# Packed query and key heads in an attention and mixture-of-experts kernel, and each chunk's results made and stored by halves of the features

## The edit

Two heads now share a strip of 32 partitions, so queries and keys take 256 columns each in place of 512: `project_qk` has two products per group in place of four. The queries are copied once; the keys are copied twice by ScalarE, each time scaled per partition by a column of zeros and ones (`halves`) that keeps one of the two heads. The scores of an image are eight products of 228 columns in place of sixteen of 114; the transposed scores stay sixteen of 114. The latents' copies `cdh` and `cdl` are doubled, and the values of a group are projected an iteration later. The zero padding of the weights, which GpSimd set, goes.

The order of the work changes too. VectorE's routing steps for the first four images move ahead of `maxima_out`, one image earlier for most; the normalised tokens of groups 2 and 3 for the experts come one image later. The last normalisation's scales (images 8 to 15) go from VectorE to GpSimd. GpSimd makes each expert's low weights in three pieces. In the embedding some steps are reordered and the patch products of two tiles are split in two. At the end of a chunk, a semaphore after the last expert's products of the first half of the features lets ScalarE copy that half while the second half's products run; the transposes, the additions and the stores go by halves of the features, each store with 512 B runs where they were 1,024 B.

The diff's core (declarations, renamed semaphores and the reordering in the embedding are left out):

```diff
 NB = 4
-AW = 3 * C + 2 * NB * 128
+AW = 5 * C
 AQ = 3 * C
-AK = AQ + NB * 128
+AK = AQ + C
...
+        def by_strips(w, at, a):
+            return w[:, at:at + C].rearrange("p (t i a d) -> p t i a d", t=2, i=NB, a=2)[:, :, :, a, :]
+        def in_order(x, a):
+            return x.rearrange("p (t a i d) -> p t a i d", t=2, a=2, i=NB)[:, :, a, :, :]
...
         def qk_bank(s):
...
-            return qk[G_ % 2][:, s // 2, 2 * (s % 2):2 * (s % 2) + 2, :]
+            return (proj_a, proj_b)[s]
...
-        CHAINS = ((1, 3), (3, 6), (Z_COL[2], Z_COL[3]), (Z_COL[3], Z_COL[4] + 1), (H_COL[9], Z_COL[5] + 1),
-                  (0, 4), (H_COL[12], NCOL), (4, 8))
-        THIRD = (5, 7)
+        CHAINS = ((1, 3), (Z_COL[1], Z_COL[1] + 1), (3, 5), (Z_COL[2], Z_COL[3]), (5, 6), (Z_COL[3], Z_COL[4] + 1),
+                  (H_COL[9], Z_COL[5] + 1), (0, 4), (H_COL[12], NCOL), (4, 8), (8, NI))
+        PATCH = (0, 2, 4)
+        THIRD = (7, 9, 10)
...
             def chunk_out(c):
-                sp.wait_ge(res_ready, 2 * c + 2)
-                for a, b in ((0, 96), (96, T)):
-                    sp.dma_start(out.rearrange("(c i) t n -> t c i n", i=4)[a:b, c:c + 1, :, :],
-                                 res[a:b, :, :].unsqueeze(1)).then_inc(out_sent, 16)
+                for k in range(2):
+                    cols = slice(k * 128, (k + 1) * 128)
+                    sp.wait_ge(res_ready, 2 * c + k + 1)
+                    sp.dma_start(out.rearrange("(c i) t n -> t c i n", i=4)[:, c, :, cols],
+                                 res[:, :, cols]).then_inc(out_sent, 16)
             for n in range(2, NE * NC):
                 c, e = n // NE, n % NE
...
-            def qk_out(g, s):
-                act.wait_ge(qk_ps, 4 * g + s + 1)
+                after(act, v_ps, g - 1)
+                act.copy(cdh[g % 2][:, :, :], two_tiles(proj_a)).then_inc(cdh_ready, 1)
+            def keys_out(g):
+                act.wait_ge(qk_ps, 2 * g + 2)
                 after(act, st_ps, 2 * g - 2)
-                act.copy(qk_tiles(g, s), two_tiles(qk_bank(s))).then_inc(qk_act, 1)
+                if g == 0:
+                    act.wait_ge(halves_set, 2)
+                for a in range(2):
+                    act.activation(head_keys[g % 2][:, a, :, :], two_tiles(qk_bank(1)), ACT.Identity,
+                                   scale=halves[:, a:a + 1]).then_inc(keys_ready, 1)
...
+                dve.wait_ge(qk_ps, 2 * g + 1)
                 after(dve, st_ps, 2 * g - 2)
-                dve.tensor_copy(qk_tiles(g, s), two_tiles(qk_bank(s))).then_inc(qk_dve, 1)
+                dve.tensor_copy(queries[g % 2][:, :, :], two_tiles(qk_bank(0))).then_inc(queries_ready, 1)
...
-            def third_norm(first, n):
-                third_aggregates(first, n)
-                rsqrt(T, slice(first, first + n), mv3, rstd3, offset3, nt3)
-                dve.sem_inc(ln3_ready, 1)
...
             tokens_in(1)
             token_moments(3, 6)
-            seeds(2)
-            qk_out(0, 1)
+            seeds(3)
+            low_latents(0)
             embedded(3)
-            qk_out(0, 3)
+            queries_out(0)
...
...
                 else:
                     p = (n + 2) // 2
                     if p < G:
-                        qk_out(p, 3)
+                        queries_out(p)
...
+                if n == 10:
+                    distances(0)
+                if n == 11:
+                    in_zone(0)
+                if n == 12:
+                    largest(0, 8)
+                if n == 13:
+                    largest(0, 9)
+                if n == 14:
+                    combined(0)
                 if n + 1 < NI:
                     maxima_out(n + 1)
                 divide(n - 1)
                 if n % 2 == 1:
-                    p = (n + 3) // 2
-                    if p < G:
-                        qk_out(p, 1)
-                    if n in (7, 11, 13):
-                        x2_low((0, 2, 3)[(7, 11, 13).index(n)])
+                    if n in (7, 13):
+                        x2_low(0 if n == 7 else 2)
                 else:
                     p = (n + 4) // 2
                     if p < G:
                         low_x(p)
                 if n in (5, 9):
                     third_aggregates(n - 5, 4)
-                    seeds(5 if n == 5 else 7)
+                    seeds(7 if n == 5 else 9)
                 if n == 6:
                     for t in (4, 5):
                         tokens_in(t)
                     token_moments(12, NI)
-                    seeds(6)
-                if n == 10:
+                    seeds(8)
+                if n == 9:
                     dve.wait_ge(descend_set, NE)
                     logits(0)
-                if n == 11:
-                    distances(0)
                 if n == 12:
-                    in_zone(0)
-                    largest(0, 8)
-                if n == 13:
-                    largest(0, 9)
+                    dve.wait_ge(scales_ready, 10)
+                    x2_norm(2)
                 if n == 14:
-                    combined(0)
+                    x2_norm(3)
+            x2_low(3)
...
             def results(c):
-                dve.wait_ge(o_ps, c + 1)
                 after(dve, out_sent, 32 * c)
-                for half, ps in enumerate((proj_b, psY)):
-                    dve.tensor_tensor(res[:, 2 * half:2 * half + 2, :],
-                                      h[:, 4 * c + 2 * half:4 * c + 2 * half + 2, :],
-                                      ps[0:T, :].rearrange("p (i n) -> p i n", i=2), ALU.add).then_inc(res_ready, 1)
+                for k, ps in enumerate((proj_b, psY)):
+                    cols = slice(k * 128, (k + 1) * 128)
+                    dve.wait_ge(o_ps, 2 * c + k + 1)
+                    dve.tensor_tensor(res[:, :, cols], h[:, 4 * c:4 * c + 4, cols],
+                                      ps[0:T, :].rearrange("p (i n) -> p i n", i=4), ALU.add).then_inc(res_ready, 1)
...
                     third_moments(NI - 1)
-                    third_norm(8, 8)
+                    third_aggregates(8, 8)
+                    seeds(10)
+                if n == 1:
+                    dve.wait_ge(scales_ready, 11)
...
             def project_qk(g, s):
-                which = s // 2
                 if s == 0:
                     pe.wait_ge(cdh_ready, g + 1)
                     pe.wait_ge(cdl_ready, g + 1)
+                    if g == G - 2:
+                        pe.wait_ge(lg_ready, 1)
+                else:
                     after(pe, v_ready, g)
-                    if g == G - 2:
-                        pe.wait_ge(lgT_ready, 1)
-                elif s == 2:
-                    pe.wait_ge(qk_act, 2 * g + 1)
-                elif s == 3:
-                    pe.wait_ge(qk_dve, 2 * g + 1)
                 for k in range(2):
-                    at = (AQ, AK)[which] + (2 * (s % 2) + k) * 128
+                    at = (AQ, AK)[s] + k * 128
                     last = three_pass(pe, qk_bank(s)[:, k * TG:(k + 1) * TG], attw_h[:, at:at + 128], attw_l[:, at:at + 128],
-                                      cdh[:, 1 - which, :], cdl[:, 1 - which, :], True, True)
+                                      cdh[g % 2][:, 1 - s, :], cdl[g % 2][:, 1 - s, :], True, True)
                 last.then_inc(qk_ps, 1)
...
             def scores(n):
...
-                    pe.wait_ge(qk_dve, n + 2)
+                    pe.wait_ge(keys_ready, n + 2)
+                    pe.wait_ge(queries_ready, n // 2 + 1)
...
                 triangles(causal)
-                for j in range(NB):
+                for t in range(2):
                     for i in range(NB):
-                        last = score_part(n, i, j, True)
+                        last = pe.matmul(bank(i)[0:T, 2 * t * T:2 * (t + 1) * T].rearrange("p (a k) -> p a k", a=2),
+                                         queries_of(n, i, t), keys_of(n, i, t), start=False, stop=(t == 1), skip_group_check=True)
                 last.then_inc(s_ps, 1)
...
                 for j in range(NB):
                     for i in range(NB):
-                        last = score_part(n, i, j, False)
+                        last = pe.matmul(bank(i)[0:T, j * T:(j + 1) * T], keys_of(n, i, j // 2)[:, j % 2, :],
+                                         queries_of(n, i, j // 2), start=False, stop=(j == NB - 1), skip_group_check=True)
                 last.then_inc(st_ps, 1)
...
                     scores(n + 1)
...
                     if p < G:
-                        project_qk(p, 2)
-                        project_qk(p, 3)
-                        project_v(p)
+                        project_qk(p, 0)
+                        project_qk(p, 1)
...
                 transposed_scores(n)
...
                 if n % 2 == 1:
-                    p = (n + 3) // 2
+                    p = (n + 1) // 2
                     if p < G:
-                        project_qk(p, 0)
-                        project_qk(p, 1)
```

(66 more changed lines are left out.)

227 lines of the change are left out of this document (118 added, 109 removed).

## What the kernel has to compute

```python
h = tokens(x, ...)                         # 16 images, 36 patches + class token, projected, normalised
h = concatenate([h, txt], axis=1)          # [16, 114, 256]: 1 + 36 + 77 tokens
# attention, 16 heads of 16, causal
xn = layernorm(h)
c_kv = xn @ W_dkv.T                        # 128 latents
q = (xn @ W_dq.T @ W_uq.T).reshape(B, T, 16, 16)
k_eff = (W_dq.T @ W_uq.T @ W_uk).reshape(16, 16, 128)
v_eff = (W_uv.T @ W_o.T) by head
attn = softmax(causal(q . (k_eff c_kv) / sqrt(16)))
h = h + attn @ (c_kv v_eff)
# mixture of 8 experts, every expert computed for every token
x2 = layernorm(h)
w = routing_weights(x2 @ Wr / temperature) # sigmoid, golden zone, fallback on the top two
out = sum_e w[e] * ((silu(x2 @ Wg[e]) * (x2 @ Wu[e])) @ Wd[e])
h = h + out                                # float32, [16, 114, 256]
```

## Where the time went without the edit

| what | before |
|---|---|
| time, median of 3 runs (lowest to highest) | 457.46 us (456.9 to 460.91) |
| the profiled execution's own time / its span | 457.9 us / 456.2 us |
| TensorE busy, share of the span | 414.2 us, 91% |
| VectorE / ScalarE / GpSimd busy | 258.0 / 187.1 / 147.3 us |
| mean granted TensorE clock | 0.976 |
| share of the chain that ended last: TensorE / VectorE / ScalarE | 80% / 9% / 4% |

### Profiler output for the unedited kernel

The page is one execution under the profiler, slowest core; times in us unless marked ns, Lnnn a source line. Parts: engine busy times, 40 slices in busy tenths (PEclk is TensorE's granted clock), DMA queues, the critical chain, the costliest instruction groups (busy, mean ns, idle before and its releaser), DMA issues.

```text
span 456.2 us, 9920 instructions
## 1 busy us (share of the span) xinstructions
PE 414.2 (91%) x4029; PEld 363.0 (80%) x4029; DVE 258.0 (57%) x562; ACT 187.1 (41%) x326; POOL 147.3 (32%) x185
## 2 busy tenths in 40 slices
PE   3988989999899947598999999999999999999993
PEld 2777678887788826487899988998999999999992
DVE  4687866767956775437478523666344444444442
ACT  5333436565566532353773325523232232323220
POOL 4224114343433230035634423323323332423240
PEclk9999999999999987598999999999999999999999
DMA  8640000020210220032130201201212111030101
GB/s 211 189 147 12 14 1 23 3 71 7 70 45 31 70 70 3 1 63 49 63 111 20 43 22 22 83 23 21 43 42 61 42 20 43 22 82 21 42 0 41
DMA packets 12441, 22.26 MB, mean 49 GB/s; under 512 B 1939, under 2 KB 10559, under 8 KB 12268
## 3 DMA queue, kind: packets, MB, share of 16 engines
q1 hardware_dynamic: 12396, 21.63, 17.6%
HBM read 19.09 MB, written 1.93 MB: 46 GB/s over the span
## 4 chain that ended last, share of the span: by engine, by line
PE 80%; DVE 9%; ACT 4%; issue 3%; DMA 2%; POOL 1%; POOLq 0%; SPq 0%; DVEq 0%; ACTq 0%
PE ring L88 11%; PE ring L89 11%; PE ring L90 11%; PE ring L1436 5%; PE proj_a L88 4%; PE proj_a L90 4%; PE proj_a L89 4%; PE trans L88 3%; PE trans L90 3%; PE trans L89 3%; PE psY L1509 2%; PE ring L1356 2%; DVE mx L1035 2%; DMA wproj<-in_W_proj 2%; ACT probs L741 2%
## 5 line engine op out<-in xcount | busy, mean ns | idle before, releaser
L641 POOL TENSOR_TENSOR hf<-sg,wu 128x456 f32<-128x456 f32 x64 | 74.7, 1172 | 155.3 <-DVE wu L1243 114.2
L88 PE MATMUL ring<-x2h,expert_w_hi 128*128 128x456 f32 x256 | 95.3, 372 | 2.2 <-DVE wu L1243 2.2
L89 PE MATMUL ring<-x2h,expert_w_lo 128*128 128x456 f32 x256 | 95.0, 371 | 0.0
L90 PE MATMUL ring<-x2l,expert_w_hi 128*128 128x456 f32 x256 | 94.3, 368 | 0.0
L1243 DVE TENSOR_TENSOR wu<-ring,wb 128x456 f32<-128x456 f32 x64 | 40.1, 632 | 86.5 <-PE ring L90 72.5
L856 ACT ACTIVATE sg<-ring 128x456 f32<-128x456 f32 x64 | 35.3, 552 | 109.0 <-PE ring L90 108.9
L1250 DVE TENSOR_TENSOR hl<-hf,hh 128x456 fp32r<-128x456 f32 x64 | 53.0, 836 | 23.1 <-ACT hh L863 21.9
L88 PEld LDWEIGHTS ring<-x2h,expert_w_hi 128*128 128x128 f32 x256 | 48.4, 189 | 7.5 <-issue 2.5
L90 PEld LDWEIGHTS ring<-x2l,expert_w_hi 128*128 128x128 f32 x256 | 48.4, 189 | 5.0
L89 PEld LDWEIGHTS ring<-x2h,expert_w_lo 128*128 128x128 f32 x256 | 48.5, 189 | 4.5
L863 ACT CAST hh<-hf 128x456 fp32r<-128x456 f32 x64 | 36.2, 572 | 36.4 <-POOL hf L641 36.3
(11 more groups left out here) (236 smaller groups left out, 738.4 us busy)
## 6 DMA issues: line engine op xcount, KB each, us to landing
wb<-routing_rows SPq DMA_DIRECT2D x32, 228.0 KB, 3.1
stage<-in_expert_weights SPq DMA_DIRECT2D x8, 768.0 KB, 4.8
praw<-in_patches SPq DMA_DIRECT2D x5, 324.0 KB
out_tokens<-res SPq DMA_DIRECT2D x4, 384.0 KB
h<-in_txt SPq DMA_DIRECT2D x2, 616.0 KB
raw<-in_attn_weights SPq DMA_DIRECT2D x1, 1024.0 KB, 15.5
wproj<-in_W_proj SPq DMA_DIRECT2D x1, 768.0 KB, 8.1
h<-emb SPq DMA_DIRECT2D x16, 36.0 KB
```

The lines of the kernel that those rows point to most:

```text
L88: pe.matmul(out, whi, xhi, start=first, stop=False)
L89: pe.matmul(out, wlo, xhi, start=False, stop=False)
L90: return pe.matmul(out, whi, xlo, start=False, stop=last)
L641: pool.tensor_tensor(hf[m][:, :], sg[m][:, :], wu[m][:, :], ALU.mult).then_inc(hf_ready, 1)
```

## Timing with the edit

Change in run time: -5.0%.

The kernel after takes 435.27 us (median of 4 runs, 434.01 to 436.56) against 457.18 us (456.88 to 460.91) of the kernel before beside it: a ratio of 0.9503 with a 95% interval of 0.9444 to 0.9562. The profiled execution took 436.56 us, the longest of the four, and its span is 434.8 us, against 456.2 us before.

A forecast was written before the change was run, and what follows sets the result against it. The prediction took TensorE to bound the kernel, with no idle time in the middle of attention. Its terms, 11 + 1 + 8 + 3 + 2 + 1 + 1 = 27 us, took 457.5 to about 431 us, range 423 to 441 us.

The forecast's parts named there:

- The end of attention: From 160 to 195 us: routing steps one image earlier, in VectorE's gap, return 8 of 14 idle us, fuller clock 3 us.
- the removed products: Middle of attention: halved query and key products save 1.5 us in each of eight groups, 12 us, counted as 11.
- the four small terms: Wider score products 1 us, last scales on GpSimd 2 us, halves at the end 1 us, embedding 1 us.
- The wider score products: Attention's scores: wider products move the same columns, yet were given a saving of 1 us.
- The last scales on GpSimd: Start of the experts: moving the last scales off VectorE removes most of a 2.2 us wait, counted as 2 us.
- The end, 1 us,: Kernel's end: halves overlap one copy and part of the transposes and additions, saving about 1 us, once.
- The embedding: The embedding's changes were said to give about 1 us.
- The rival: Attention's four-bank loop limits, routing steps delay transposed scores: about 459 us; no separate chance, within 1% got 0.04.

## Afterwards

### Why the prediction was right, and which of its terms were wrong

The forecast was 431 us with a range of 423 to 441 us; the kernel takes 435.3 us. Direction and range held: 21.9 us were saved where 27 us were forecast. The end of attention, forecast as 8 us of waiting and 3 us of clock, was sized well; the removed products, priced at 11 us, were priced too high; and of the four small terms, 5 us together, the three that can be read from the profiles gave 0.7 us.

**The main cause** is the place of the routing steps on VectorE. Each image goes through four shared PSUM banks: scores, VectorE's maxima (2.1 us), transposed scores, ScalarE's exponentials. Behind the division of an image the routing steps delay the next maxima, and TensorE with them; between the maximum and the copy of the transposed maxima they fill a time in which VectorE waits for TensorE anyway (0.2 to 2.0 us in four images of the kernel before). Moving them there, with ScalarE's exponentials for them one iteration earlier and nothing else, took the kernel before from 457.0 to 447.4 us (9.6 us); moving VectorE's steps alone out of there again in the kernel after cost 12.5 us (447.8 against 435.3 us). Starting them one image earlier added 1.4 us by the medians, within the noise. The stretch from the weighted values of image 8 to the experts, 66.2 us before, was 55.2 us with that move alone and 51.8 us with the whole change. The move took two more things out of the largest wait, 6.0 us: a wait of 1.9 us of VectorE for ScalarE's exponentials, and 3.1 us by which one small operation was stretched beside a GpSimd pass. Which part of the 9.6 us is owed to the place itself was not separated from these. In the kernel after, ScalarE's order stayed as it was, and the operations that stretched beside GpSimd (two of 1.2 us and one of 1.4 us) add up to about 3 us of the 12.5 us, so there the place is the larger part. With the 7.7 us of the removed products (below), 17 to 20 of the 21.9 us are accounted for; the rest, the later tokens of groups 2 and 3 among it, was not measured by itself.

**This term was priced at 8 us, with 3 us for the clock.** The sum of 11 us lies between the two measurements, 9.6 and 12.5 us. In the stretch from the values of image 8 to the experts TensorE's idle time fell from 15.5 to 5.9 us, 9.6 us, and its busy time by 4.9 us; about 2.4 us of that are two groups' products at 1.2 us each, which leaves some 2.5 us for the clock, an estimate. One reading was wrong: the prediction took a piece of 3.31 us for VectorE's routing work, but it is a single operation, 0.19 us long elsewhere, that ended with GpSimd's pass. The clock is part of the gain, as forecast: where TensorE had waited, the same transposed scores took 1.67 to 1.72 us instead of 0.86 us, and in the stretch the granted clock was 0.87 before and 0.97 after, so the stretch was partly at 1.2 GHz and partly at 2.4 GHz. By the Trainium skill (TensorE: Matmul & The Clock Gate, HAM oscillation — how this bites in real kernels), TensorE that idles between bursts falls back to the slow clock and starts its next burst cold; the traces agree, with the 1.67 us right behind a wait on the maxima. Not every wait brought it: after the same wait of 1.7 us at the start of the experts, the products took 0.38 us each in the profiled execution of the kernel after and 0.21 us in that of the same kernel with its stores in whole rows. How the 12.5 us divides between lost overlap, the clock and the collision with GpSimd told below was not separated.

**Halving the query and key products was priced at 11 us and is worth 7.7 us.** With the removed products made again the kernel took 442.9 against 435.3 us. The step that failed is the price of 1.5 us for every one of eight runs of twelve products, with 1 us taken off for "a few images". From the values of image 1 to those of image 8, putting four runs back lengthened TensorE's busy time by 4.9 us, 1.2 us a run, and the stretch by 4.0 us; the other 0.9 us came out of TensorE's idle time, 3.5 in place of 4.4 us. The runs put back stand right behind the others and so lack the slower first product of a run of its own (0.30 us in place of 0.11), about 0.2 us a run: by that estimate 7.7 us is up to 1.5 us too low for the removed runs. In the kernel after, the waits on the maxima are still 5.9 us in ten pieces; that work removed ahead of them became such waiting is plausible and was not shown.

**The wider score products, 1 us,** gave about 0.3 us, an estimate from sixteen images: a set of scores takes 0.84 us in eight products of 228 columns and took 0.86 us in sixteen of 114. That they move the same columns was right, and should have set the term to nothing.

**The last scales on GpSimd, 2 us,** gave little: from the experts' first product to the end of the last one the kernel saved 0.7 us in all (252.0 against 252.7 us; 250.9 us, 1.7 us less than before, in the profiled executions of three of the variants, which change nothing in the scales). In GpSimd's order, behind the scales stand the low weights of an expert, three pieces of 1.3 us, ahead of the next hidden product. The chain of the kernel after:

```profile
185.59 1.66 POOL rstd L573
...
188.62 3.79 POOL expert_w_lo L618 x3
192.41 2.26 POOL hf L650 x2
...
196.08 0.63 PE trans L89
196.70 0.38 PE trans L90
```

TensorE waits 1.7 us and then, in this execution, runs at 0.38 us a product instead of 0.21 for 3.6 us; in the three others it waits the same 1.7 us and then takes 0.21 us a product. The wait left VectorE and came back on GpSimd.

**The end, 1 us,** came out 0.3 us longer (7.45 against 7.16 us). The work up to the last addition did shrink, from 3.2 to 2.1 us, because ScalarE copies the first half under the second half's products. But the time from the last addition to the end grew from 4.0 to 5.4 us, because of the new form of the stores: with the stores alone put back, in whole rows of 96 and then 18 partitions, the end takes 6.05 us. The prediction gave that form no price. What is slower about it is the number of DMA engines at work: the same 0.47 MB went at up to 131 GB/s with about 0.4 of the 16 engines busy, against up to 274 GB/s with 0.9 busy. The Trainium skill (DMA: Bandwidth & Descriptors, Why small descriptors are slow (HBM only)) says that each packet carries a fixed overhead; the traces show that this is not the cause here, as the 924 packets of the halves took 27.4 us of engine time together and the 481 of the whole rows 26.9 us. The new form differs in two ways, 512 B runs for 1,024 B and all 114 partitions in one store for 96 and 18; which of them leaves engines idle, no run separates.

**The embedding, 1 us,** cannot be seen: up to the weighted values of image 1 the kernel saved 2.2 us, while three runs of twelve products (3.9 to 4.6 us) went from that stretch. A set of transposed scores at 63.4 us ran at the low clock there, 1.67 us, which it had not before; in the profiled execution of the kernel with whole-row stores, where it took 0.89 us, the stretch was 2.1 us shorter still.

**The rival,** that the loop through the banks would limit and the routing steps delay each transposed score by as much as they now save, came about only in small part. In image 12, ahead of the copy of the transposed maxima, VectorE still waited 0.26 us for TensorE. In image 14 the thirteen routing steps outlasted the gap: TensorE waited 0.5 us for the routing weights and 1.0 us for the division behind them, and ran the next transposed scores in 1.72 us.

### What to carry to other kernels

In a loop in which two engines hand one buffer back and forth, find the point at which the helper waits for the other, and put its side work there; the same operations some instructions later cost this kernel 12.5 us of 435. Compare their length with the gap: the 2.8 us of image 14 no longer fitted. A small operation that takes ten times its neighbours' time is a reason to look at what GpSimd does in the same microseconds. An overlap gained ahead of a store is worth nothing when it is bought with a form of the store that moves the bytes more slowly: here 1.1 us were gained and 1.4 us lost. When a store is slow, look at the busy share of the DMA engines beside the GB/s, as it tells slow packets from idle engines.

### What the runs showed of the hardware

- VectorE's small operations on SBUF stretched to the end of a GpSimd operation that ran beside them: 3.29 us instead of 0.19 under GpSimd's 3.45 us pass over the low weights, with ends 0.05 us apart. With the pass in three pieces two operations took 1.2 us each, one of them a `tensor_scalar` with a single SBUF input. The maxima, which read PSUM, kept their 2.12 us under such a pass (at 163.6 us in the kernel before with the routing steps moved, where the pass ran from 163.35 to 166.80 us). The Trainium skill (SBUF — State Buffer, Who interferes with whom) states that a VectorE operation with two SBUF inputs and a GpSimd operation that reads SBUF exclude each other for a whole instruction, and that a reduction never takes part; the trace agrees with the first by the 3.29 us, and with the second by a reduction on SBUF that kept its 0.19 us between two stretched operations. Cutting GpSimd's pass in three helped little where VectorE had one small operation after another to issue: it stretched two by 2.1 us together with the steps behind the division, and three by 2.8 us with the steps at their old places, against 3.1 us by the whole pass.
- Twice as many products of half the columns cost nothing where four strips run side by side: 0.86 us for sixteen and 0.84 us for eight.
- A chunk's 456 KB stored as two halves of the features, 114 partitions each in runs of 512 B, landed 1.4 us later behind the last addition than in whole rows of 1,024 B from 96 and 18 partitions. The packets took 27 us of engine time in both; the DMA engines' busy share was about 0.4 against 0.9.
